# Transposed stores of quantized weight tiles, moved within their slots of an attention loop

**Profiler page.** The page is one execution under the profiler, slowest core; times in us unless marked ns, Lnnn a source line. Parts: engine busy times, 40 slices in busy tenths (PEclk is TensorE's granted clock), DMA queues, the critical chain, the costliest instruction groups (busy, mean ns, idle before and its releaser), DMA issues.

```text
span 3043.0 us, 24618 instructions; the slowest of 8 cores (3025.4 to 3043.0 us)
## 1 busy us (share of the span) xinstructions
PE 1721.3 (57%) x7994; PEld 767.2 (25%) x7994; DVE 995.6 (33%) x1745; ACT 755.6 (25%) x1290; POOL 418.9 (14%) x557
## 2 busy tenths in 40 slices
PE   4530405166665654556655555555532977959598
PEld 1110102122222321222222222222220332323233
DVE  3423333344444543433444443433421020110201
ACT  2310000322113213332333333332322203032230
POOL 0002222133331101111112121121110000000000
PEclk9865857577777876777777777777765998979799
DMA  5514342322222201111112222221114322122130
GB/s 140 166 37 146 83 128 85 116 70 70 70 69 70 68 27 48 69 63 59 59 66 71 68 70 62 73 63 59 59 66 147 94 69 80 45 76 76 56 97 28
DMA packets 90838, 233.36 MB, mean 77 GB/s; under 512 B 23860, under 2 KB 23989, under 8 KB 90696
## 3 DMA queue, kind: packets, MB, share of 16 engines
q1 hardware_dynamic: 64440, 160.32, 17.6%
q0 software_dynamic: 26272, 71.47, 6.8%
HBM read 193.85 MB, written 37.88 MB: 76 GB/s over the span
## 4 chain that ended last, share of the span: by engine, by line
PE 38%; DMA 18%; DVE 16%; issue 11%; ACT 10%; POOL 4%; SPq 1%; DVEq 1%; ACTq 0%; POOLq 0%
PE pE L1417 8%; PE pO L1459 7%; PE pO L1211 5%; PE pE L1114 5%; DMA amst<-wfc_in 5%; DMA amst<-wpj_in 4%; PE pE L1139 4%; ACT h_stage L742 3%; DVE qkf L973 3%; POOL qt L949 2%; DMA wm<-wmod_in 2%; DMA q_stg<-q_sc 2%; DVE amx L634 2%; ACT qkf L943 2%; PE pE L755 2%
## 5 line engine op out<-in xcount | busy, mean ns | idle before, releaser
L949 POOL TENSOR_TENSOR qt<-qt,qkf 128x1024 f32<-128x1024 f32 x64 | 149.8, 2341 | 956.4 <-ACT qkf L943 921.8
L1417 PE MATMUL pE<-h,wfcst 128*128 128x512 bf16 x1024 | 246.4, 384 | 3.7 <-DVE lora L1397 3.7
L1459 PE MATMUL pO<-wpj_sb,hid 128*128 128x512 bf16 x1024 | 226.4, 379 | 15.8 <-DVE outb L1475 12.1
L1114 PE MATMUL pE<-ak_fm,q_stg 128*128 128x512 bf16 x512 | 147.8, 460 | 127.8 <-DMA q_stg<-q_sc 120.7
L634 DVE TENSOR_REDUCE amx<-amst 128x1 f32<-128x256 f32 x256 | 106.7, 417 | 176.0 <-DMA amst<-wpj_in 90.9
L1211 PE MATMUL pO<-u_tm,alphaT 128*128 128x512 bf16 x512 | 152.2, 470 | 15.1 <-DVE alphaT L1090 15.1
L943 ACT ACTIVATE qkf<-qki 128x512 f32<-128x512 int32 x128 | 80.6, 629 | 316.1 <-DVE qki L940 316.1
L755 PE MATMUL pE<-h_stage,wkaT 128*128 128x512 bf16 x512 | 126.9, 414 | 29.9 <-ACT h_stage L742 29.9
L1459 PEld LDWEIGHTS pO<-wpj_sb,hid 128*128 128x128 bf16 x1024 | 97.7, 98 | 137.9 <-issue 24.5
L631 POOL DMA_DIRECT2D amst<-wfc_in x128 | 68.7, 537 | 462.8 <-DVE amx L639 312.0
L733 PE MATMUL pT<-idb,xnb 128*128 128x128 bf16 x256 | 32.4, 306 | 176.0 <-DVE xnb L721 176.0
(11 more groups left out here) (187 smaller groups left out, 2637.6 us busy)
## 6 DMA issues: line engine op xcount, KB each, us to landing
wfcst<-wfcq_sc SPq DMA_DIRECT2D x128, 256.0 KB, 2.6
wm<-wmod_in SPq DMA_DIRECT2D x32, 768.0 KB, 4.7
x_st<-x_in SPq DMA_DIRECT2D x48, 512.0 KB, 4.1
amst<-wfc_in POOLq DMA_DIRECT2D x128, 128.0 KB, 2.6
amst<-wpj_in POOLq DMA_DIRECT2D x128, 128.0 KB, 2.5
wst<-wfc_in SPq DMA_DIRECT2D x32, 512.0 KB, 3.6
wst<-wpj_in SPq DMA_DIRECT2D x32, 512.0 KB, 4.9
wfcq_sc<-qbf POOLq DMA_DIRECT2D x32, 256.0 KB, 2.3
```

Source lines behind the costliest of these rows:

```text
L949: t_dd = em("gpsimd", lambda e, qt=qt, qkf=qkf: e.tensor_tensor(out=qt[:], in0=qt[:], in1=qkf[:], op=OP.subtract), waits=[("s", t_kf)], in ...
L1114: t_eA = em("tensor", lambda e, oc=oc, jb=jb, p=p: e.matmul(out=s.pE[:, jb * 512:(jb + 1) * 512], lhsT=s.q_stage[p][:, oc * 128:(oc + 1) * ...
L1417: t_mm = em("tensor", lambda e, ic=ic, oc=oc, p=p, sl=sl: e.matmul(out=s.pE[:, sl * 512:(sl + 1) * 512], lhsT=wfcst[p][:, ic * 128:(ic + 1 ...
L1459: t_mm = em("tensor", lambda e, tt=tt, vc=vc, hc=hc: e.matmul(out=s.pO[:, vc * 512:(vc + 1) * 512], lhsT=hid[:, hc * 512 + tt * 128:hc * 5 ...
```

**Old kernel.**

| what | value |
|---|---|
| time, 2 runs | 3043.78 and 3064.1 us, median 3053.94 us |
| profiled execution | 3044.52 us, its slowest core spans 3043.0 us |
| TensorE matmul busy | 1721.3 us, 57% of the span |
| VectorE busy | 995.6 us, 33% |
| ScalarE busy | 755.6 us, 25% |
| GpSimd busy | 418.9 us, 14% |
| chain that ended last | PE 38%, DMA 18%, DVE 16%, issue 11%, ACT 10%, POOL 4% |
| one tile of queries, from one start of the matmuls of L1211 (1500.51) to the next (1568.63) | 68.12 us |

**Reference program.**

```python
x = L0_attn_x                                   # (4, 4096, 1024) f32
mod = (silu(L0_c) @ L0_wmod).reshape(4, 6, 1, -1)
sa, ca, ga, sb, cb, gb = (mod[:, i] for i in range(6))
ga = (2 * (ga >= 0) - 1) * maximum(abs(ga), 0.25)   # gb likewise
h = layernorm(x) * (1 + ca) + sa
# attention: k, q, v = h Wk', h Wq', h Wv'; ak = k Wa'; u = v Wb'
# e = q ak'; out = softmax(e) u
x = x + ga * attn(h)
h = layernorm(x) * (1 + cb) + sb
# each linear of the FFN: x Wq' + b + 2 * (x A') B', where
def fake_quant_weight(w):                       # W_fc (4096, 1024), W_proj (1024, 4096)
    scale = max(abs(w)) / 127
    return clip(round(w / scale), -128, 127) * scale
h = gelu(qat_lora_linear(h, W_fc, b_fc, A_fc, B_fc))
h = qat_lora_linear(h, W_proj, b_proj, A_proj, B_proj)
x = x + gb * h
```

**Patch.** The store part of a slot (transposes, eviction, DMA) is emitted at the start of the slot and no longer at its end. In the first slot of each tile of queries it is left out; the next slot then emits two of them. Which tiles are stored, and with what content, is the same.

```diff
-    def quant_slot(self, k):
+    def quant_slot(self, k, do_store=True):
+        if do_store:
+            while self._store_next <= k - 6 and self._store_next < 64:
+                self.quant_tile_store(self._store_next)
+                self._store_next += 1
         if 0 <= k - 1 < 64:
             self.quant_stageB1(k - 1)
             self.quant_stageB2(k - 1)
@@
         if k < 64:
             self.quant_stageA(k)
-        if 0 <= k - 6 < 64:
-            self.quant_tile_store(k - 6)
 
     def quant_tile_store(self, idx):
@@
+        self._store_next = 0
+
-        def pump1():
+        def pump1(do_store=True):
             if qslot_next[0] < 70:
-                self.quant_slot(qslot_next[0])
+                self.quant_slot(qslot_next[0], do_store)
                 qslot_next[0] += 1
 
         for ic in range(NQT):
             p = ic % 2
-            pump1()
+            pump1(False)
             t_q = em("sync", lambda e, ic=ic, p=p: e.dma_start(
                 out=s.q_stage[p][:], in_=s.q_hbm[ic]),
```

**Effect.** The edit cost 3.2% of the run time.

The changed kernel takes 3146.41 us against 3046.23 us for the kernel before on the same chip: a ratio of 1.0321, 95% interval 1.0303 to 1.0339, about 100 us slower. The profiled execution spans 3144.9 us on its slowest core, against 3043.0 us. In some executions of every kernel the cores of one die had a lower granted clock and took longer; such executions are left out of ratios and differences here, and such cores out of readings of traces.

What follows compares the result with a forecast made beforehand. In attention the engines take turns, so work put in front delays the whole tile of queries: 8 tiles at 3.7 us and 6 at 5.2 us make 61 us, taken as 70 us on 3044 us: 3115 us, range 3085 to 3140 us.

Steps and rivals of the forecast that it cites:

- The eviction's part: Slot two: second eviction waits for the first tile's store, 3.1 us (wfc) or 3.7 us (wpj); next slot's eviction 0.6 us.
- the rounding's wait: ScalarE's rounding to qbf waits for its own slot's store: fits in for wfc, adds about 0.5 us for wpj.
- A warning: Stores in the attention loop: if the landing counts from the end of GpSimd's issue, loss nearer 85 us; 70 us taken.
- the surcharge of 9 us: Whole attention loop: the tiles' sum of 61 us was raised to 70 us, in view of the later-landing case's 85 us.
- slot four: Fourth slot of a tile: VectorE idles 2.44 us before its update, which hides the eviction.
- The missing eviction in slot one: First slot: loses its eviction, but the wait is for the load of queries, which hangs on the update: no gain.
- Only 14 of 16 tiles paid: Attention loop: stores start in the second tile, so 14 tiles pay, 8 with wfc at 3.7 us, 6 with wpj at 5.2.
- The other side: Weights' transposes, no longer behind an eviction, save TensorE a microsecond in each of 16 tiles: about 3030 us; faster by over 2%: 0.03.
- the 36 us forecast: Follow-up forecast, moved stores with one semaphore per buffer: 14 tiles x 2.6 us lost to the evictions' place, about 3082 us.

**Why the prediction was wrong.**

**The cause, and what the prediction had right.** The kernel became 3.21% slower (1.0303 to 1.0339), about 100 us, because two instructions came to wait for stores that had only just been issued: VectorE's second eviction in the slot that now stores two tiles, and ScalarE's rounding into `qbf` in every slot that stores ahead of it. Both wait for all stores emitted so far. With the stores in their new place but one semaphore per buffer, the kernel took 0.9982 of the time before (0.9935 to 1.0029). Not all of that is the loop: the same semaphores in the kernel before, its order untouched, took 15 us off, 11 us of it in the slots after the loop. Within the attention loop (medians of the cores) the loss of 99 us divides into 86 us for these waits (1143.3 - 1056.9) and 13 us for the place itself (1056.9 - 1044.1). The prediction named this cause, and forecast 70 us of loss, 3115 us.

**The eviction's part was priced rightly.** The kernel emits four slots of quantization per tile of queries; the change leaves the store out of the first and puts two in the second. In the slot with two stores it put 0.15 + 2.3 us before the second eviction (tiles of the matrix wfc) or 0.15 + 2.9 us (tiles of wpj), 3.1 and 3.7 us a tile of queries in all, and 0.6 us for the eviction in the next slot: 55 us over 14 tiles. With only the eviction's wait left in the changed kernel, the stretch from the first to the second row maximum, which holds that slot, grew by 3.3 and 3.7 us, and the loop was 1096.3 - 1044.2 = 52.1 us longer, the 13 us for the place included.

**The step that failed: the rounding's wait.** The prediction let it fit in for wfc, gave it 0.5 us for wpj in that slot, and 0.4 us for wpj in the slot behind the second maximum: 6 x 0.9 = 5.4 us. Taking that wait alone out of the changed kernel shortened the loop from 1143.3 to 1096.3 us, by 46.9 us. The growth that went with it was 0.3 us for wfc and 3.8 us for wpj between the two maxima, and 0.6 us and 3.1 us in the rest of the tile. The two waits overlap in part: taken the other way round, with only the rounding's wait left the ratio was 1.0195 (1.0158 to 1.0232), with only the eviction's 1.0170 (1.0146 to 1.0194).

**Why the rounding's wait was so long.** The prediction took the page's median of the kernel before, 2.9 us, for every store of wpj. Over the loops of all eight cores of the changed kernel it held for the store that the second eviction waits for (median 2.86 us), but not for the stores that the rounding waits for: 4.75 us for the second of the doubled slot, 4.63 us for the one in the slot behind the second maximum. These stores are followed within about 1 us by one or two loads of 512 KB; in the kernel before a store began several us after the loads of its slot. These are the timelines of before and of after, for one such slot of wpj:

```profile
2040.32 0.33 SPq L929 DMA_DIRECT2D wst<-wpj_in  x1
2040.70 0.42 SPq L1206 DMA_DIRECT2D x_st<-x_in  x1
...
2047.24 0.90 POOL L1035 DMA_DIRECT2D wpjq_sc<-qbf  x1
```

```profile
2120.31 0.89 POOL L1037 DMA_DIRECT2D wpjq_sc<-qbf  x1 [3.95 <-DVE qbf L1026]
2120.98 0.33 SPq L929 DMA_DIRECT2D wst<-wpj_in  x1
2121.36 0.42 SPq L1210 DMA_DIRECT2D x_st<-x_in  x1
...
2123.01 0.43 DVE L940 CAST qki<-qt 128x512 int32<-128x512 f32 x1
2125.09 1.15 ACT L991 ACTIVATE qbf<-qkf,pjscale_col 128x1024 bf16<-128x1024 f32 x1 [17.86 <-DMA wpjq_sc<-qbf]
2126.33 0.63 ACT L943 ACTIVATE qkf<-qki 128x512 f32<-128x512 int32 x1
```

The store of 2120.31 landed after 4.70 us, and the rounding (L991) began only then. The conversion (L943), whose input was ready at 2123.44, began at 2126.33, 2.9 us later; in the kernel before that interval was 0.15 us. With one semaphore per buffer and the stores in their new place these stores still took 4.72 and 4.66 us in the median, with the old place 2.86 and 2.88 us: the longer landing goes with the place and not with the waits. That store and loads share the DMA engines is the likely reason; no run moved the loads alone, so it stays open.

**A warning, half taken.** The prediction said that a landing counted from the end of GpSimd's issue would give 85 us, and took 70 us. The traces show that the landing counts from the start of the issue (2.3 to 2.9 us, as the page had it), and that the start comes 0.54 us behind the eviction's end, not 0.15 us. That is 0.4 us for each of up to three stores a tile, 16 us at most, and doesn't carry the missing 30 us; the surcharge of 9 us had the right sign for another reason.

**What held.** In slot four the eviction disappears in VectorE's idle time: 2.44 us of it before the update, before and after. The missing eviction in slot one gained nothing: with a store in every slot the piece from the second maximum to the next tile's first took about as long (41.8 and 44.8 us for wfc and wpj) as without one in the first (41.8 and 44.4 us). Only 14 of 16 tiles paid. The other side, earlier transposes of the weights that let TensorE go on, is not seen: with the waits relaxed in both, the loop with moved stores took 1056.9 us and with stores in the old place 1044.1 us.

**What to carry to other kernels.**

A wait for the count of one semaphore over all stores cost nothing in this loop as long as the store had been issued a slot ago (1044.2 us with it, 1044.1 us without). With the store at the front of its slot, each wait behind it became a wait for a landing, here 3 to 5 us behind the eviction. So list every engine's waits that the moved transfer comes to stand in front of, and price each: the one on ScalarE, taken for nearly free, carried 47 of 99 us. Give each buffer in a ring its own semaphore before moving a store, and ask of each wait which transfer it needs: that took 86 of the 99 us out of the loop, and gave the kernel before 15 us. And take a transfer's time from a place where the same loads run beside it. The Trainium skill, page "DMA: Bandwidth & Descriptors", section "Why a DMA increments its semaphore by 16 and not by 1", asks for one semaphore per slot in flight so that counts aren't mistaken; the runs here show that it is also a matter of time.

**What the runs showed of the hardware.**

- From the end of an eviction to the start of GpSimd's DMA instruction 0.54 to 0.56 us passed in nearly all cases where GpSimd was waiting for it, even with GpSimd idle for 23 us before it (a few took 0.75 to 1.7 us). In the loop of the kernel before it was 2.56 us, since GpSimd was at its subtraction (L949, 2.34 us).
- From there a 256 KB store of 128 rows landed in the changed kernel in 2.3 to 4.3 us, and one whose destination pieces are 256 bytes in 2.8 to 6.7 us, over all cores and the stores of the attention loop from the third tile of queries on. With loads of 512 KB issued 0.7 to 1.1 us behind, the medians were 2.47 and 4.75 us; with none issued before the store had landed 2.28 and 2.86 us.
- A run of 32 matmuls of 128x512 after idle time was not of constant length. The windows of the profile below give, after the stretch and its length, the busy time of PE, PEld, DVE, ACT and POOL, the granted clock, DMA share and GB/s; the first is of the kernel before, the second of the changed kernel with one semaphore per buffer.

```profile
1500.50:1506.00 5.50, 5.49 (x14) 1.98 (x15) 0.00 (x0) 0.00 (x0) 0.43 (x1) 0.52 0.12 48
```

```profile
1567.80:1573.30 5.50, 5.49 (x20) 2.30 (x21) 0.00 (x0) 0.00 (x0) 0.52 (x1) 0.76 0.01 3
```

  In the first 5.5 us of the run the granted clock was 0.52 (nearly all of it at 1.2 GHz) and 14 matmuls ran; in the other it was 0.76 and 20 ran. Ahead of it TensorE had, in the first case, 16 transposes at the end of the scores and 7.81 us of idle time; in the second 8 transposes, 2.69 us idle, 16 transposes and 6.06 us idle; 8 more transposes and 0.94 us followed in both. Over the last 15 tiles such runs of the kernel before had a mean of 9.48 us, those of the other kernel 8.93 us, though single ones reached 10.0 us there. With the first half's scores (9.24 and 8.82 us in the mean) that is about 1 us per tile, likely a part of why the moved stores cost 13 us and not the 36 us forecast once the waits were gone. It goes with the place of the stores and not with the semaphores: the means of the cores for the 32 matmuls are 9.36 to 9.61 us in the kernel before, 9.38 to 9.63 us there with one semaphore per buffer, and 8.75 to 8.98 us with the moved stores. No run isolated what makes the clock differ.
